# Attention in plain fp32 with strips of the array, the router joined to the output projection, and an unrolled expert loop

## The edit

The host now also gives x transposed. The mean of the layer norm is taken out of the weights of query and router (`wqc`), and the inverse deviation is multiplied into the queries through a row made by a product with a diagonal. Keys, queries, values, scores, probabilities and outputs are plain fp32. For the scores, keys are copied twice with alternate heads zeroed (`odd_even`), and each product contracts 32 rows with 256 columns; two groups, in different strips of rows, are issued one after the other. Values are stationary, 32 columns a head, and the output comes transposed, four heads in four strips of columns. It is evicted, transposed back and divided by the sums. The router's logits come as eight more columns of the output projection, added to x's own. Maxima of the scores are taken one slot ahead, score products two. The first expert is loaded after the fifth slot. The expert part is unrolled, with one load of an expert's number per tile on TensorE.

```diff
-    kbd = sb("kbd", [P, 2, 4, HPC, P], F32R)
-    qb = sb("qb", [P, 2, 4, P], F32R)
-    vx = sb("vx", [P, NB, NH, VW], BF16)
+    kb = sb("kb", [P, KC, 2, 2, NTOK // 2])
+    qT = sb("qT", [P, KC, NTOK])
+    v = sb("v", [P, NB, NH, VW])            # VW = 32
...
 # TensorE
-                    mm3(bank, qb[:, u, c, :], qb[:, u, KC + c, :], keys(0), keys(1), False, True
-                        ).then_inc(scores_done, 1)
+            def strips(first, part):
+                b, c = first // GPB, first % GPB // 2
+                for i in range(2):
+                    rows = slice(STRIP * (2 * i + part), STRIP * (2 * i + part) + STRIP)
+                    key = kb[rows, c, b % 2, :, bass.ts(b // 2, P)]
+                    mm = nc.tensor.matmul(ps[:, (first + i) % 4, 2 * P * part:2 * P * part + 2 * P].rearrange("p (h k) -> p h k", h=2),
+                                          qT[rows, c, bass.ts(b, P)], key, start=False, stop=part == 1)
...
+            def scores_first(first):
+                if first >= 4:
+                    pe.wait_ge(exp_done, first - 2)
+                for n in (first, first + 1):
+                    nc.tensor.matmul(ps[:, n % 4, :].rearrange("p (h k) -> p h k", h=GH), identb,
+                                     mask.unsqueeze(1).to_broadcast([P, GH, P]), start=True, stop=False)
+                strips(first, 0)
+            def scores_rest(first):
+                pe.wait_ge(strips_done, first // 2 + 1)
+                strips(first, 1)
...
                     for j in range(GH):
-                        nc.tensor.matmul(o, pth[:, n % 2, j * P:(j + 1) * P], v, start=True, stop=False)
-                        mm = nc.tensor.matmul(o, ptl[:, n % 2, j * P:(j + 1) * P], v, start=False, stop=True)
+                        mm = nc.tensor.matmul(ps[VW * j:VW * j + VW, 6, g * P:(g + 1) * P], v[:, b, GH * g + j, :],
+                                              pT[:, n % 2, j * P:(j + 1) * P], start=True, stop=True)
...
+                    for g in range(GPB):
+                        mm = nc.tensor.transpose(ps[:, 7, g * P:(g + 1) * P], oT[:, g * P:(g + 1) * P], identf)
...
-                        mm = nc.tensor.matmul(ps[:, 7, 0:D], attT[:, c, :], wo[:, c, :], start=c == 0, stop=c == KC - 1)
+                        mm = nc.tensor.matmul(ps[:, 7, 0:R], attT[:, c, :], wo[:, c, :], start=c == 0, stop=c == KC - 1)
-                b = block_due(s, X1T_LAG)
-                if b is not None:
-                    pe.wait_ge(x1_done, b + 1)
-                    for c in range(KC):
-                        mm = nc.tensor.transpose(ps[:, 6, c * P:(c + 1) * P], xs[:, b, c * P:(c + 1) * P], identf)
-                    mm.then_inc(x1T_done, 1)
-                    router(b)
...
 # ScalarE: odd groups; VectorE: even groups
-                    nc.scalar.activation(pth[:, n % 2, :], ps[:, 2 + n % 2, :], ACT.Copy, scale=PSCALE).then_inc(pth_done, 1)
+                    nc.scalar.copy(pT[:, n % 2, :], ps[:, 4 + n % 2, :]).then_inc(pT_act, 1)
-                    nc.vector.scalar_tensor_tensor(ptl[:, n % 2, :], ps[:, 2 + n % 2, :], PSCALE,
-                                                   pth[:, n % 2, :], ALU.mult, ALU.subtract).then_inc(ptl_done, 1)
+                    nc.vector.tensor_copy(pT[:, n % 2, :], ps[:, 4 + n % 2, :]).then_inc(pT_dve, 1)
...
 # VectorE
+            diagonal(0)
+            keys(0)
+            keys(1)
+            queries(0)
+            queries(1)
+            statistics(1)
...
 # SyncE
+            sp.wait_ge(xr_done, 1)
+            load_expert(0)
+            load_expert(1)
...
 # the expert part, on each engine
-            schedule(pe, moe, ROUNDS, Y_LAG)
+            for i in range(ROUNDS):
+                moe(i, range(SLOTS))
+            moe(ROUNDS, range(Y_LAG))
+            def expert_of(j):
+                return pe.value_load(tile_expert[0:1, j:j + 1], min_val=0, max_val=E - 1)
+                        if j < NTILES:
+                            experts[j + 1] = expert_of(j + 1)
```

More of the change, by code:

```diff
@@ L185, in build_gated_block @@
         in_x = [sem(f"in_x{i}") for i in range(2)]
[L186 to L203, removed]
+        in_xT = [sem(f"in_xT{i}") for i in range(2)]
+        in_q, in_kv, in_const, in_o = (sem("in_" + n) for n in ("q", "kv", "const", "o"))
@@ L270, in build_gated_block @@
         HALF = NTOK // 2
[L272 to L283, removed]
+        QUERY_BANK = [4, 5, 7, 6]
@@ L285, in _ @@
+        ROW_BANK = [6, 7]
+        VALUE_BANK = [7, 6, 7, 7]
+        block = stack.enter_context(nc.Block())
         @block.sync
         def _(sp):
-            sp.dma_start(xs[:, 0:NB // 2, :], x_v[:, 0:NB // 2, :]).then_inc(in_x[0], 16)
             for half in range(2):
[L289 to L308, removed]
@@ L376, in _ @@
         def _(pool):
+            nc.gpsimd.memset(mean_of[:, :], QSCALE / D).then_inc(mean_of_set, 1)
             nc.gpsimd.memset(mhalf[:, :, :], -0.5).then_inc(mhalf_set, 1)
+            nc.gpsimd.memset(onesf[:, :], 1.0).then_inc(onesf_set, 1)
             nc.gpsimd.memset(one[:, :], 1.0).then_inc(mhalf_set, 1)
-            nc.gpsimd.memset(mean_of[:, :], 1.0 / D).then_inc(mean_of_set, 1)
             nc.gpsimd.memset(unused[:, 0:1], 0.0).then_inc(ys_free, SLOTS)
-            for half in range(2):
+            pool.wait_ge(mhalf_set, 2)
@@ L384, in _, with root_x @@
+            nc.gpsimd.memset(v[:, :, :, HD:HD + 1], 1.0).then_inc(pads_set, 1)
+            def root_x(half):
+                pool.wait_ge(eps1, half + 1)
                 t = bass.ts(half, NB // 2)
-                pool.wait_ge(eps1, half + 1)
-                if half == 0:
-                    pool.wait_ge(mhalf_set, 2)
-                nc.gpsimd.tensor_tensor(rstd[:, t, :], mv[:, t, 1:2], mhalf[:, t, :], ALU.pow).then_inc(rstd1, 1)
-                if half == 0:
-                    for hf in range(2):
-                        tok = bass.ts(hf, HALF)
-                        pool.wait_ge(c_hi, hf + 1)
-                        nc.gpsimd.tensor_tensor(cT[:, 1, tok], rawc[:, tok], f(cT[:, 0, tok]), ALU.subtract).then_inc(c_split, 1)
@@ L405, in split_expert @@
+            root_x(0)
+            nc.gpsimd.memset(v[:, :, :, HD + 1:VW], 0.0).then_inc(pads_set, 1)
+            root_x(1)
+            pool.wait_ge(rrow_set, 2)
+            for c in range(KC):
+                pool.wait_ge(q_raw, c + 1)
+                q = qT[:, c, HALF:NTOK]
+                nc.gpsimd.tensor_tensor(q, q, rrow, ALU.mult).then_inc(q_scaled, 1)
             def split_expert(e):
@@ L484, in _ @@
                 pool.wait_ge(weighted, q + 1)
-                nc.gpsimd.tensor_tensor(xs[:, t, :], xs[:, t, :], ys[:, t, :], ALU.add).then_inc(last_done, 1)
+                nc.gpsimd.tensor_tensor(xs[:, t, 0:D], xs[:, t, 0:D], ys[:, t, :], ALU.add).then_inc(last_done, 1)
         @block.scalar
         def _(act):
-            act.wait_ge(in_kv, 32)
-            nc.scalar.copy(wkv, rawkv).then_inc(wkv_hi, 1)
-            act.wait_ge(in_c, 32)
-            for hf in range(2):
-                nc.scalar.copy(cT[:, 0, bass.ts(hf, HALF)], rawc[:, bass.ts(hf, HALF)]).then_inc(c_hi, 1)
@@ new lines, in _, with keys, values @@
+            nc.scalar.dma_start(wkv, Wkv2).then_inc(in_kv, 16)
+            nc.scalar.dma_start(ctx, ctx2).then_inc(in_kv, 16)
+            def keys(c):
+                act.wait_ge(k_done, 2 * c + 1)
+                for i in range(2):
+                    nc.scalar.activation(kb[:, c, 0, i, :], ps[:, 2 * c, :], ACT.Copy, scale=odd_even[:, i:i + 1]
+                                         ).then_inc(k_act, 1)
+            def values(n):
+                act.wait_ge(v_done, n + 1)
+                if n == 0:
+                    act.wait_ge(pads_set, 2)
+                first = NB // 2 * (n // 2) + n % 2
+                for i in range(2):
+                    nc.scalar.copy(v[:, first + 2 * i, :, 0:HD], ps[:, VALUE_BANK[n], D * i:D * i + D].rearrange("p (h d) -> p h d", d=HD)
+                                   ).then_inc(v_out, 1)
@@ new lines, in inverse_row, with raw_queries @@
+            def inverse_row(half):
+                act.wait_ge(r_done, half + 1)
+                if half == 1:
+                    act.wait_ge(q_set, KC)
+                nc.scalar.copy(rrow, ps[:, ROW_BANK[half], :]).then_inc(rrow_set, 1)
+            def raw_queries(c):
+                act.wait_ge(q_done, KC + c + 1)
+                nc.scalar.copy(qT[:, c, HALF:NTOK], ps[:, QUERY_BANK[KC + c], :]).then_inc(q_raw, 1)
+            act.wait_ge(in_const, 32)
+            keys(0)
+            inverse_row(0)
@@ L530, in _ @@
+            keys(1)
+            values(0)
+            values(1)
+            nc.scalar.activation(tg[:, :], gate, ACT.Tanh).then_inc(tg_set, 1)
+            for s in range(LAST_SLOT + 1):
+                b = block_due(s, OPROJ_LAG)
                 if b is not None:
@@ L541, in _ @@
                     else:
-                        act.wait_ge(v3_done, NB // 2)
```

(225 more changed lines are left out.)

445 lines of the change are left out of this document (131 added, 314 removed).

## The program it belongs to

```python
def xattn(q, latent_kv, Wq, Wkv_expand, Wout):
    qp = q @ Wq.T
    k, v = jnp.split(latent_kv @ Wkv_expand.T, 2, axis=-1)
    scores = jnp.einsum('bhqd,bhkd->bhqk', qh, kh) / sqrt(16)
    attn = softmax(where(causal, scores, min))
    return (attn @ vh).transpose(0, 2, 1, 3).reshape(b, sq, H) @ Wout.T
def ffn(x, Wr, Wg, Wu, Wd):
    topk_w, topk_idx = top_k(softmax(x @ Wr), 2)          # weights scaled to sum 1
    output += w_i * ((silu(x @ Wg[i]) * (x @ Wu[i])) @ Wd[i])   # over the 8 experts
x = x + tanh(g_xattn) * xattn(layernorm(x), ctx, Wq, Wkv, Wout)
x = x + tanh(g_ffn) * ffn(layernorm(x), Wr, Wg, Wu, Wd)
```

## The kernel as it stood

| | before |
|---|---|
| median of three runs | 226.65 us |
| the profiled execution, its span | 227.23 us, 225.4 us |
| PE, ACT, DVE, POOL busy in the span | 160.4, 111.0, 132.1, 127.3 us |
| 0 to 30 us, PE busy | 13.9 us of 30 |
| block of attention, 81 to 93 us: PE, DVE, ACT busy, clock | 9.86, 7.96, 7.60 us of 12, 0.95 |
| routing, 120 to 140 us: PE, DVE busy, clock | 12.9, 13.8 us of 20, 0.58 |
| experts, 144 to 206 us: PE busy, clock | 58.0 us of 62, 1.00 |

### Profiler output for the unedited kernel

How to read it: one execution, slowest core, us unless ns; L and a number is a source line. 1 busy time by engine, 2 the same in 40 slices (tenths; PEclk the granted TensorE clock), 3 DMA queues, 4 the chain that set the end, 5 groups by cost and what they waited for, 6 DMA issues and landing times.

```text
span 225.4 us, 3879 instructions
## 1 busy us (share of the span) xinstructions
PE 160.4 (71%) x1087; PEld 126.3 (56%) x1088; DVE 132.1 (59%) x324; ACT 111.0 (49%) x316; POOL 127.3 (56%) x155
## 2 busy tenths in 40 slices
PE   0185968887878796869755649997999799993000
PEld 0163747675756575658543423686888588882000
DVE  7899855884767667675748593443444344440341
ACT  2374728883757556664663180344445444542010
POOL 0669307999969485039294105748686868435121
PEclk9999979998899979996999555999999999999555
DMA  6802265456271727161000001313232324212773
GB/s 198 267 9 41 70 168 197 90 179 189 41 215 37 202 57 217 39 198 52 3 1 22 23 28 47 102 63 111 78 105 84 106 80 98 65 68 71 212 239 107
DMA packets 23136, 23.56 MB, mean 105 GB/s; under 512 B 3216, under 2 KB 19344, under 8 KB 23120
## 3 DMA queue, kind: packets, MB, share of 16 engines
q1 hardware_dynamic: 20912, 17.33, 26.5%
q0 software_dynamic: 2208, 6.03, 9.1%
HBM read 14.04 MB, written 5.11 MB: 85 GB/s over the span
## 4 chain that ended last, share of the span: by engine, by line
PE 42%; DVE 24%; ACT 13%; issue 9%; DMA 6%; POOL 3%; SPq 1%; POOLq 0%; ACTq 0%; DVEq 0%
PE ps L842 9%; PE ps L844 9%; PE ps L843 9%; ACT prob L545 8%; DVE negm L691 4%; PE ps L931 4%; DVE nrm L637 4%; DMA kbd<-yout 4%; PE ps L1049 2%; PE ps L1028 2%; PE ps L903 2%; ACT pth L528 2%; PE ps L920 2%; DMA kbd<-xnd,idx 2%; DVE kbd L617 2%
## 5 line engine op out<-in xcount | busy, mean ns | idle before, releaser
L545 ACT ACTIVATE prob<-ps,negm 128x128 f32<-128x128 f32 x128 | 36.8, 381 | 28.8 <-DVE negm L691 28.8
L691 DVE TENSOR_REDUCE negm<-ps 128x4 f32<-128x512 f32 x32 | 22.0, 686 | 25.3 <-PE ps L844 25.2
L474 POOL DMA_INDIRECT yout<-stage,idx x23 | 22.7, 985 | 17.4 <-ACT stage L607 15.3
L413 POOL TENSOR_TENSOR W<-stage,W 128x512 fp32r<-128x512 f32 x24 | 30.6, 1276 | 1.9
L410 POOL TENSOR_TENSOR W<-stage,one 128x512 fp32r<-128x512 f32 x24 | 25.0, 1040 | 11.4 <-DMA stage<-Wd 11.4
L464 POOL DMA_INDIRECT kbd<-xnd,idx x23 | 22.4, 974 | 13.5 <-DVE idx L789 8.4
L931 PE MATMUL ps<-cst,prob 128*128 128x128 f32 x128 | 22.0, 299 | 7.4 <-ACT prob L545 7.4
L931 PEld LDWEIGHTS ps<-cst,prob 128*128 128x128 f32 x128 | 16.5, 153 | 16.4 <-ACT prob L545 13.6
L698 DVE SCALAR_TENSOR_TENSOR ptl<-ps,pth 128x512 f16<-128x512 f32 x32 | 21.9, 685 | 4.1 <-ACT pth L528 3.7
L813 DVE TENSOR_TENSOR nrm<-ps,prob 128x256 f32<-128x256 f32 x23 | 9.8, 424 | 22.6 <-ACT prob L594 22.6
L842 PE MATMUL ps<-kbd,qb 128*128 128x512 f32 x32 | 20.5, 641 | 0.0
(11 more groups left out here) (147 smaller groups left out, 422.3 us busy)
## 6 DMA issues: line engine op xcount, KB each, us to landing
stage<-Wgu SPq DMA_DIRECT2D x8, 512.0 KB, 4.3
kbd<-W SPq DMA_DIRECT2D x64, 32.0 KB, 2.0
qb<-W SPq DMA_DIRECT2D x8, 256.0 KB, 2.7
stage<-Wd SPq DMA_DIRECT2D x8, 256.0 KB, 4.7
kbd<-yout SPq DMA_DIRECT2D x4, 384.0 KB, 5.7
xs<-x SPq DMA_DIRECT2D x2, 512.0 KB, 4.9
xnd<-nrm SPq DMA_DIRECT2D x8, 128.0 KB, 3.0
out<-xs SPq DMA_DIRECT2D x8, 128.0 KB, 2.0
```

The lines of the kernel that those rows point to most:

```text
L413: nc.gpsimd.tensor_tensor(W[:, e, 1, part], src, f(W[:, e, 0, part]), ALU.subtract).then_inc(w_split, 1)
L474: nc.gpsimd.indirect_dma_start(yout, bass.IndirectOffsetOnAxis(ap=idx[:, 1, j:j + 1], axis=0), ys[:, n, :], None).then_inc(y_sent[n], 16)
L545: op = nc.scalar.activation(prob[:, n % 2, j * P:(j + 1) * P], ps[:, n % 2, j * P:(j + 1) * P], ACT.Exp, bias=negm[:, n % 2, j:j + 1])
L691: nc.vector.tensor_reduce(negm[:, n % 2, :], ps[:, n % 2, :].rearrange("p (h k) -> p h k", h=GH), AX_X, ALU.max, negate=True).then_inc(neg ...
```

## Forecast, written ahead of the run

The prediction took attention to be bound by a chain handing each group of four heads from engine to engine, not by one engine. Its terms: 226.65 - 16 - 13 - 2.5 - 3 = 192 us, range 182 to 207 us.

## Timing with the edit

New time over old: 0.919, so faster.

The changed kernel took 209.62 us, the median of four runs (206.93 to 212.87), against 226.25 us; the ratio is 0.919 with an interval of 0.908 to 0.930. (Two of the four runs, of 210.43 and 212.87 us, lie over 1.5% above the fastest and are in the median but not in the ratio, and the profile is of the first of them.) Run again later it took 209.24 us against 225.34 us, ratio 0.925 (0.916 to 0.934). It is faster by about 17 us where 34 were forecast, and 209.62 lies above the range of 182 to 207 us.

A forecast was written before the change was run, and what follows sets the result against it.

The forecast's parts named there:

- The steady block: One block of attention: TensorE about 8.5 us, ScalarE 6.2, VectorE 6.5; with waits taken as 9.8 us.
- First exponentials at about 16 us: Start of attention: statistics, inverse row and key and query copies, about 0.7 us each; 16 us saved.
- 3 us for the work moved into the first slots: Start of attention: work moved there was to cost 3 us, taken off the 16 us saved by shorter blocks.
- Eight blocks at 9.8 us from first exponentials to last residual: Whole of attention: 9.8 us a block in place of 11.8, 16 us saved before the 3 us for moved work.
- the old 94 us: Attention in the kernel before, first exponentials at 32.4 us to last residual at 126.5 us, 11.8 us a block.
- Behind attention: Stages after attention: 2.5 us saved by the router product and its eviction, 3 us by unrolling.
- The router product's leaving: Behind attention: the router product and its eviction leave the chain, 2.5 us saved.
- The unrolled experts: Expert part: unrolling takes away two stops of about 1.5 us, 3 us saved.
- The direction: Whole kernel: faster by over 1% at 0.94, within 1% at 0.02, slower by over 1% at 0.04.

## Looking back

### Why the prediction was wrong: TensorE's work ahead of and between the first blocks was not in the sum

I forecast 192 us and the kernel took 209.6 us, 17 us less than before and not 34. The main cause of the shortfall: once row strips of the array, copies and a deeper look-ahead had taken the other engines' waits away, TensorE was the wall from 8.9 us on, and about 24 us of its work outside the blocks, in plain fp32 and partly at half clock, stood in that wall. With 18 of the 20 narrow router products left out the kernel took 202.6 us in place of 209.2, with the queries made in one bf16 pass 204.3 us, and with both 198.0 us: 11.2 us come back with two of the five kinds of that work, and with the half clock that followed one of them.

The step of the prediction that failed is its treatment of TensorE outside the steady blocks: it timed the start by VectorE's operations alone (16 us), put 3 us for the work moved into the first two blocks, and let the whole of attention scale with the block. In its place the runs showed TensorE with only 1.6 us of gaps from 8.9 to 103 us: a start at 23.6 us, 11.5 us in the first two blocks, and a tail that did not shrink.

The work is read from the chain of the changed kernel: keys 2.08 + 1.11 us, four query jobs 3.71 + 1.72 + 1.91 + 1.93, two rows of inverse deviations 1.07 + 1.05, router products 4.39 + 1.71, and some 3.2 us for the values.

Point by point:

- The steady block, forecast at 9.8 us (8.5 us of TensorE and 1.3 us of waits), took 9.15 us, all of it TensorE and no waits, with VectorE and ScalarE busy for 6.2 us where 6.5 and 6.2 were forecast. The strips do run side by side: two products of 256 columns over 32 rows each took 0.63 us together, where two of 264 columns over all 128 rows took 1.09. The Trainium skill, TensorEngine Tiling (Array Packing), "Key Properties", says that tiles of the array run in parallel. The trace agrees, with a factor of 1.7 for two.
- "First exponentials at about 16 us": they came at 23.6 us, 7.6 us late. This term followed VectorE's operations alone, statistics and copies of keys and queries. VectorE waited 6.2 us for the second pair of keys, which TensorE reached only at 17.45 us, behind two query jobs and a row. The context had landed at 8.87 us, and the first query job ran at half speed, 3.71 us for what later took 1.72.
- "3 us for the work moved into the first slots": the first two blocks took 29.8 us where two steady ones take 18.3, so 11.5 us, 8.5 more than allowed. In it are the last query job, values, a row, 6.1 us of router products, and the half clock.
- "Eight blocks at 9.8 us from first exponentials to last residual": the true form is 31 slots (a slot is one group of four heads, a quarter of a block) of 2.29 us, 71 us, and a tail from the start of the last exponentials to the last residual. The tail was 10.7 us before and is 12.2 us now, as the output goes through one more eviction (0.60 us) and transpose (0.67 us). The clock fell to half for 3.4 us of the tail in both kernels, so it doesn't explain the growth. 71 + 12.2 is 4.8 us more than 78.4; by the trace it is 3.8, as the slots from 53.4 us on took 0.9 us less than that. Dividing the old 94 us by eight had spread the old tail over the blocks, as if it would shrink with them.
- The half clock: the 20 narrow router products, 8 columns each, start at 39.4 us, and the granted clock falls from 1.00 to 0.50 (2.4 to 1.2 GHz) at 42.3 us, up to 52.5 us. With wide bf16 products of the same length in their place the clock stayed at 1.00 and the last residual ended 2.6 us sooner; the whole time fell by 1.1 us, which is within the uncertainty. Behind the router products the half clock cost 3.0 us (7.1 us of work against 4.05). With the queries shortened, the narrow products started at 34.0 us and were over at 38.6 us, and the half clock came from about 38.8 us to 45.6 us; the products took 4.6 us there in place of 6.2, so the half clock cost some 1.6 us more inside them. The Trainium skill, TensorE: Matmul & The Clock Gate, "What's actually happening", says that the clock follows how busy the array has been. The trace agrees that the load brings it down, but TensorE had been counted as busy all the time: what differed was 8 columns of plain fp32 with weights that change, instead of 432 columns of bf16 with the same weights. Which of these decides is not shown.
- Behind attention, forecast 5.5 us: 7.7 us measured. The router product's leaving gave 1.9 us (from last residual to first transposes of gathered tokens 13.5 before, 11.6 now) against 2.5. The unrolled experts gave 4.1 us against 3; the kernel before with that part alone unrolled took 221.8 us in place of 225.8. The other 1.7 us are mostly the last gather, 8.3 us before and 6.7 now; it took 6.4 to 8.2 us in the other runs, whose code behind attention is the same, so this is not the change's.

The check: 225.4 - 208.5 us of span are 16.9, and 9.2 (attention) + 1.9 + 4.1 + 1.7 are 16.9. Against the forecast: its terms put the last residual at 16 + 78.4 + 3 = 97.4 us, and it ended 19.9 us later, 7.6 of them the start, 8.5 the first two blocks, 3.8 the tail. Less the 2.2 us that the stages behind gave beyond their 5.5, this is 17.7 us, about the miss of the whole (209.6 against 192 us). The direction and the unrolling were right, and so was the block's size, though with waits in it that were not there. The start and the first slots were priced by the chain of the old kernel, in which TensorE had been busy for only 13.9 of the first 30 us and could take on work for nothing.

What stays open: how much of the 11.5 us in the first two blocks each of values, rows and queries makes by itself, since only the router products and the queries were taken out; keys, rows and values are read from the trace.

### What to carry to other kernels

When a change frees the engine that everything waited for, write down all the work of the engine that becomes the wall, from its first instruction on, and add it up; work that used to fit into its gaps now stands in line. Price a pipelined stage as slots times the period plus one tail, never as total over number of blocks. Narrow fp32 products were bad twice here: each paid for whole loads of weights, and a row of them was followed by half clock. Gather them into wide ones, or put them where TensorE waits anyway.

### What the hardware showed beyond that

A plain fp32 product of 8 columns cost as much as its two weight loads: in the router's instructions, by the chain, 4.39 us for 32, 0.14 us each, with the weight-load port busy for as long. This mixes both clocks: in the run with the shortened queries, all at full clock, it was 3.67 us for 32, 0.115 us each, and the last 8 in the changed kernel, all at half clock, took 1.71 us, 0.21 us each. These are the lines of the weight loads and of the products, busy us and mean ns, up to 53 us in the changed kernel:

```profile
L900 PE MATMUL ps<-wqc,stage 128*128 128x8 f32 x32 | 4.5, 280 | 0.0
...
L900 PEld LDWEIGHTS ps<-wqc,stage 128*128 128x128 f32 x32 | 4.4, 222 | 0.2 <-ACT nrm L426 0.2
...
L905 PEld LDWEIGHTS ps<-wqc,woN 128*128 128x128 f32 x8 | 1.8, 333 | 0.0
```

The Trainium skill, TensorEngine Tiling (Array Packing), "Instruction Overhead", gives about 60 cycles as the floor of a product, the same for 1 column as for 60. At 2.4 GHz that would be an estimate of 25 ns; the 115 ns at full clock here, in step with the loads, show that with fp32 weights that change each time the load is the floor that counts.

The granted clock of a page can miss a stretch. The first profile of the changed kernel has 1.00 from 10 to 17 us, yet the first query job took twice what the second took. In the second profile of the same kernel the records are there:

```profile
8.00:15.00 7.00, 6.10 (x9) 2.31 (x10) 2.10 (x3) 2.55 (x3) 1.94 (x2) 0.52 0.71 253
```

The six warm-up products at 1.0 to 3.9 us were followed by two gaps of 1.1 and 1.8 us, waits for DMAs, and full speed came at about 15 us.
